# Reciprocal roots of the last batch's attention heads: VectorE Newton steps in place of GpSimd's power

### Which function is being tuned?

```python
# x: 8 batches x 256 tokens x 256, float32
x = layernorm(x + hyena_conv(x))          # stage A: convolution by FFT
x = layernorm(x + fwht_mlp(x))            # stage B: gated MLP, Walsh-Hadamard
x = layernorm(x + attention(x))           # stages C and R
x = layernorm(x + top6_of_64_experts(x) + shared_mlp(x))

def rmsnorm(x):
    return x * lax.rsqrt(mean(x * x, -1) + 1.1920929e-07)
def attention(x):                          # 16 query heads, 4 key heads, width 16
    Q = rmsnorm((x @ Wq) by heads)
    V = (x @ Wv) by heads
    K = rmsnorm(V)                         # keys are the normed values
    ...                                    # softmax over 256 tokens, no masking in effect
    return rmsnorm(y @ Wo)
```

### What does the change do?

For batch 7 alone GpSimd's step C.qv does nothing. VectorE computes the factors itself right after the reduction that makes `ms`, in its own step C.qv: two preparatory operations, one operation on the bits taken as integers, and three Newton steps of three operations each, twelve instructions over 128 x 40 elements. Each waits for the one before it, save the first two, which are independent of each other. Two tiles of 128 x 40 are added. The waits for `c_rs` go away for that batch, and one count of a semaphore changes with it. The loop over the middle batches and all other batches are unaltered.

```diff
--- before.py
+++ after.py
@@ -30,6 +30,7 @@
 ET = E // EPT
 LN_EPS = 1e-5
 RMS_EPS = 1.1920929e-07
+RSQRT_SEED = float(0x5F3759DF)
 TWO_PI = 6.283185307179586
 TWO_PI_HI = 6.28125
 TWO_PI_LO = TWO_PI - TWO_PI_HI
@@ -184,6 +185,8 @@
 
         ms = sb("ms", [P, LT, HQ + HKV])
         rs = sb("rs", [P, LT, HQ + HKV])
+        msh = sb("msh", [P, LT, HQ + HKV])
+        rs2 = sb("rs2", [P, LT, HQ + HKV])
 
 
         qpad = sb("qpad", [P, LT, G, HKV, 2, DH], F32R)
@@ -366,6 +369,9 @@
 
             return bank[(0, 1, 0, 5)[rnd]]
 
+        def at_last(b):
+            return isinstance(b, int) and b == NB - 1
+
         def at_first(b):
             return isinstance(b, int) and b == 0
 
@@ -1220,13 +1226,35 @@
                 ago(dve, "c_rs", b, 2, 2)
                 V.tensor_reduce(ms[:, :, :], sq[:, :, :].rearrange("p t (h d) -> p t h d", d=DH), AX_X, ALU.add)\
                     .then_inc(S["c_ms"], 1)
+                if at_last(b):
+                    c_newton(b, ch)
+
+            def c_newton(b, ch):
+
+                at(dve, "c_ms", b, 1, 1)
+                at(dve, "c_q", b - 1, 2, 2)
+                ch.link(V.tensor_scalar(msh[:, :, :], ms[:, :, :], RMS_EPS, -0.5, ALU.add, ALU.mult))
+                ch.link(V.tensor_scalar(rs2[:, :, :], ms[:, :, :], RMS_EPS, None, ALU.add))
+                ch.settle()
+                ch.link(V.tensor_scalar(rs[:, :, :].bitcast(I32), rs2[:, :, :].bitcast(I32), -0.5, RSQRT_SEED,
+                                        ALU.mult, ALU.add))
+                ch.settle()
+                for _ in range(3):
+                    ch.link(V.tensor_tensor(rs2[:, :, :], rs[:, :, :], rs[:, :, :], ALU.mult))
+                    ch.settle()
+                    ch.link(V.tensor_tensor(rs2[:, :, :], rs2[:, :, :], msh[:, :, :], ALU.mult))
+                    ch.settle()
+                    ch.link(V.scalar_tensor_tensor(out=rs[:, :, :], in0=rs2[:, :, :], scalar=1.5, in1=rs[:, :, :],
+                                                   op0=ALU.add, op1=ALU.mult))
+                    ch.settle()
 
             def c_split(b):
                 ch = chains["C"]
                 at(dve, "c_v", b, 1, 1)
                 ago(dve, "c_qt", b, 1, 1)
                 for t in range(LT):
-                    at(dve, "c_rs", b, t + 1, 2)
+                    if not at_last(b):
+                        at(dve, "c_rs", b, t + 1, 2)
                     heads = bank[3 + t][:, 0:HQ * DH].rearrange("p (h g d) -> p g h d", g=G, d=DH)
                     q = qn[:, t, :].rearrange("p (g h d) -> p g h d", g=G, d=DH)
                     k = kn[:, t, :].rearrange("p (h d) -> p h d", d=DH)
@@ -1574,6 +1602,9 @@
                 keep("B", b, lnB)
 
             def c_rs(b):
+
+                if at_last(b):
+                    return
                 at(pool, "c_ms", b, 1, 1)
                 ago(pool, "c_q", b, 2, 2)
                 for t in range(LT):
@@ -1589,7 +1620,7 @@
                 ago(pool, "c_wod", b, 1, 1)
                 Gp.tensor_tensor(out=rms[:, :], in0=ssq[:, :], in1=rms_eps[:, 0:LT], op=ALU.add)\
                     .then_inc(S["c_pool"], 1)
-                at(pool, "c_pool", b, 2, 2)
+                at(pool, "c_pool", b, 1 if at_last(b) else 2, 2)
                 Gp.tensor_tensor(out=rms[:, :], in0=rms[:, :], in1=mhalf[:, 0:LT], op=ALU.pow).then_inc(S["c_rms"], 1)
 
             def r_rows(b):
```

### Where does the old version spend its time?

The page is one execution under the profiler, slowest core; times in us unless marked ns, Lnnn a source line. Parts: engine busy times, 40 slices in busy tenths (PEclk is TensorE's granted clock), DMA queues, the critical chain, the costliest instruction groups (busy, mean ns, idle before and its releaser), DMA issues.

```text
span 668.8 us, 11043 instructions
## 1 busy us (share of the span) xinstructions
PE 560.5 (84%) x3658; PEld 411.2 (61%) x3658; DVE 428.0 (64%) x1362; ACT 250.8 (37%) x498; POOL 304.8 (46%) x364
## 2 busy tenths in 40 slices
PE   5646978899999998999998999786675699996794
PEld 3435766667767857856856865744324477875462
DVE  3767554837876887886886886545724555554165
ACT  2503403525524533543543543351343455552000
POOL 1152003104204833843852752755862456776464
PEclk9856988999999999999999999899677999999588
DMA  8999960000000110110010010012805556523972
GB/s 338 374 274 311 387 232 1 0 1 1 1 2 0 55 49 0 42 59 0 34 67 0 25 65 1 26 42 100 348 19 174 160 174 192 162 98 109 417 271 69
DMA packets 45143, 78.30 MB, mean 117 GB/s; under 512 B 3941, under 2 KB 35467, under 8 KB 44592
## 3 DMA queue, kind: packets, MB, share of 16 engines
q1 hardware_dynamic: 34848, 55.56, 25.2%
q0 software_dynamic: 7104, 16.98, 7.3%
q10 hardware_dynamic: 3152, 5.26, 2.2%
HBM read 37.09 MB, written 43.98 MB: 121 GB/s over the span
## 4 chain that ended last, share of the span: by engine, by line
PE 57%; DVE 14%; POOL 8%; issue 8%; ACT 8%; DMA 3%; DVEq 0%; POOLq 0%; ACTq 0%
PE ps L766 9%; PE ps L694 8%; PE ps L777 5%; PE ps L1033 4%; ACT store_c L521 4%; PE ps L970 4%; PE ps L823 3%; PE ps L835 3%; PE ps L930 3%; PE ps L946 3%; PE ps L717 2%; POOL xdisp L1623 2%; PE ps L739 2%; PE ps L793 2%; POOL xtok L1552 2%
## 5 line engine op out<-in xcount | busy, mean ns | idle before, releaser
L1623 POOL DMA_INDIRECT xdisp<-send,slots x84 | 86.6, 1031 | 27.3 <-issue 27.3
L521 ACT ACTIVATE store_c<-ps 128x1024 f32<-128x1024 f32 x64 | 62.0, 1021 | 62.0 <-PE ps L823 62.0
L1634 POOL DMA_INDIRECT routed<-mix_gy,mix_where x64 | 62.8, 981 | 39.1 <-issue 26.2
L777 PE MATMUL ps<-w_sb,hT 128*128 128x256 f32 x256 | 62.2, 393 | 2.2 <-DVE hT L1199 2.2
L766 PE MATMUL ps<-x1hi,w13hi 128*128 128x256 f32 x256 | 60.9, 320 | 2.3 <-DVE hT L1199 2.2
L694 PE MATMUL ps<-xT,win 128*128 128x256 f32 (+1 forms) x192 | 54.0, 430 | 8.7 <-DMA win<-in_w_in 3.1
L777 PEld LDWEIGHTS ps<-w_sb,hT 128*128 128x128 f32 x256 | 48.0, 194 | 16.0 <-issue 7.2
L1584 POOL TENSOR_TENSOR rs<-rs,mhalf 128x20 f32<-128x20 f32 x16 | 56.7, 3555 | 0.6
L1559 POOL TENSOR_TENSOR rstdA<-mvA,ln_eps 128x2 f32<-128x2 f32 x8 | 1.6, 195 | 114.6 <-DVE mvA L1107 114.6
L766 PE MATMUL ps<-x1lo,w13hi 128*128 128x256 f32 x256 | 52.4, 287 | 0.0
L766 PE MATMUL ps<-x1hi,w13lo 128*128 128x256 f32 x256 | 52.1, 286 | 0.0
(11 more groups left out here) (238 smaller groups left out, 1225.3 us busy)
## 6 DMA issues: line engine op xcount, KB each, us to landing
routed<-send SPq DMA_DIRECT2D x1, 12288.0 KB, 81.4
mix_wex<-routed SPq DMA_DIRECT2D x7, 1536.0 KB, 10.6
xdisp<-send SPq DMA_DIRECT2D x1, 8832.0 KB, 48.8
mix_gx<-xdisp SPq DMA_DIRECT2D x16, 552.0 KB
mix_wex<-in_wexp SPq DMA_DIRECT2D x1, 6144.0 KB, 20.2
xtok<-in_x SPq DMA_DIRECT2D x1, 2048.0 KB, 18.0
w13raw<-in_w SPq DMA_DIRECT2D x2, 1024.0 KB, 20.6
out<-mix_lnE ACTq DMA_DIRECT2D x8, 256.0 KB, 3.3
```

The source lines that it names most:

```text
L521: nc.scalar.activation(prob[n % 2][:, 2 * p:2 * p + 2, :], ps[:, 3 + 2 * p:5 + 2 * p, :], ACT.Exp)\
L777: last = mm(halves(bank[1])[:, t, :], hT[:, h, t * P:(t + 1) * P], w2_sb[:, h, :], start=h == 0, stop=h == HT - 1)
L1623: Gp.indirect_dma_start(out=xdisp, out_offset=bass.IndirectOffsetOnAxis(ap=to[:, t, k:k + 1], axis=0), in_=row[:, t, :], in_offset=None, b ...
L1634: Gp.indirect_dma_start(out=routed, out_offset=bass.IndirectOffsetOnAxis(ap=where[:, j, i:i + 1], axis=0), in_=gy[:, j % YBUF, i, :], in_o ...
```

### What were the times without the change?

| what | value |
|---|---|
| time, median of 3 runs | 666.33 us (664.48 to 668.22) |
| profiled execution | 671.15 us, its span 668.8 us |
| mean granted TensorE clock | 0.932 |
| PE (matmul) busy | 560.5 us, 84% |
| DVE (VectorE) busy | 428.0 us, 64%, 1362 instructions |
| POOL (GpSimd) busy | 304.8 us, 46%, 364 instructions |
| ACT (ScalarE) busy | 250.8 us, 37% |
| power of the head factors, POOL, all batches | 16 instructions, 56.7 us, mean 3555 ns |
| share of the chain that ended last | PE 57%, DVE 14%, POOL 8%, issue 8%, ACT 8%, DMA 3% |

### What did the forecast say?

The prediction took batch 6's routing, not batch 7's head factors, to set the end, through the message copy, last sends and experts' first load. 666.3 + 2.7 us for the Newton instructions = 669.0 us, range 666.3 to 671.5 us in 8 of 10 cases.

### What happened to the run time?

Run time went up by 0.56%.

| | before | after |
|---|---|---|
| time, median (range) of 17 runs each | 666.64 us (663.15 to 671.44) | 670.30 us (667.02 to 672.32) |
| ratio, 95% interval | | 1.0056 (1.0037 to 1.0074) |
| profiled execution, its span | 671.15 us, 668.8 us | 667.02 us, 665.1 us |
| DVE busy, instructions | 428.0 us, 1362 | 431.6 us, 1374 |
| POOL busy, instructions | 304.8 us, 364 | 298.6 us, 360 |

The change costs 3.7 us (2.5 to 4.9 by the interval). The two profiled executions must not be compared by their spans: here the kernel after is the shorter one, because its execution was its fastest and that of before one of its slowest. Most of that lies behind the stage in question. In the stretch from 600 to 640 us TensorE was granted 0.74 of its clock in the one and 0.91 in the other, in code that the change leaves alone.

The account below looks back on a forecast made before the run.

Parts of the forecast that it names:

- the half per cent that was called the likeliest case: Whole kernel: time within 0.5% of before, chance 0.6; slower by over 0.5% had 0.35, faster by over 0.5% 0.05.
- The 7.1 us leave a queue where they cost nothing, or nearly: GpSimd's two powers for batch 7: removing their 7.1 us gains nothing or nearly, since VectorE waits for no factor there.
- The path through the scores, the exponentials and ScalarE's message copy: Batch 6's norm delays scores, then ScalarE's message copy behind batch 7's exponentials, GpSimd's 12 last sends and experts' first load.
- The price of the instructions, 2.7 us from rows at 0.24 us each: VectorE ahead of batch 6's norm: eleven Newton steps make 2.6 us, plus 0.1 us for the second, 2.7 us.
- Each of these moves by the same amount: From batch 6's norm to the experts' first load, every step moves equally, by 2.7 us.
- strongest way to the other side: Newton operations 0.3 us each, 3.6 us, plus 0.9 us lower clock in experts' stage: 670.8 us; slower by over 0.5%, chance 0.35.
- VectorE shows no wait: At batch 7's factors: a gain needs powers delaying a later send or VectorE by contention; faster by over 0.5%, chance 0.05.

### Why was the prediction nearly right, and where it fell short?

The prediction was 669.0 us, up 0.4%, in a range of 666.3 to 671.5; measured were 670.3 us, up 0.56%. The time lies inside the range, but on the other side of the half per cent that was called the likeliest case (the measured interval, 0.37% to 0.74%, lies across that line).

**Main cause.** The change puts twelve dependent VectorE instructions in front of the norm of batch 6, and that norm begins a chain that ends in the scatter of batch 6's messages, which the experts' first load waits for. The kernel took 3.7 us more, 670.3 against 666.6 us. In its trace the norm begins 2.75 us later, counted from the reduction that makes the sums of squares of batch 7's heads, which both kernels have just ahead of this place. With the same instructions placed behind the norm, where VectorE waits for logits in any case, the ratio to the kernel before was 0.9986 (665.9 us, interval 0.9956 to 1.0016); with the instructions ahead of the norm and GpSimd's power kept, it was 1.0045 (671.1 us, interval 1.0019 to 1.0072).

**"The 7.1 us leave a queue where they cost nothing, or nearly": right.** With power and Newton instructions both left out for the last batch, the ratio to the kernel before was 0.9987 (666.7 us, interval 0.9963 to 1.0011), so a worth of more than 2.5 us is shut out and a small one is not. VectorE came to the factors 3 us after GpSimd had finished the first half of them.

**The path through the scores, the exponentials and ScalarE's message copy: right, and shown.** With that copy alone moved ahead of the exponentials the changed kernel took 667.0 us, 0.9996 of the kernel before on the same chip (0.9966 to 1.0027). Its norm was as late as ever, but GpSimd's last sends began 21.2 us after the reduction, against 24.8 us with the copy in its old place. They then waited for VectorE's last routing step, which was late too, so 21.2 us is the value of before by chance.

**The price of the instructions, 2.7 us from rows at 0.24 us each: right.** They followed one another every 0.21 to 0.24 us and moved the norm by 2.75 us. Six steps in place of three moved it by another 2.09 us, 0.232 us for each of nine instructions.

**"Each of these moves by the same amount": this step failed.** The message copy moved by 3.64 us, 0.9 us more than the norm. The sum put this growth at nothing. The prediction did name 0.9 us for a lower clock after a longer idle stretch of TensorE, but only in its strongest way to the other side, without a row for the size, and in the experts' stage. Here the 0.9 us arose between the norm and the copy, and the first load for the experts came no later than that (3.6 us later than before, as the copy). That the sizes agree is luck. The 0.9 us have two parts:

- About 0.3 us are the transposes right behind the norm. TensorE had been idle 2.12 us ahead of them where no Newton instructions stood in front, and the four took 0.83, 0.67 and 0.67 us; it had been idle 4.88 us or more where they did, and the four took 1.09 us in all four such traces. That is 0.3 us more than in the kernel before, and 0.4 us more than in the other two. The granted clock, microsecond by microsecond, goes with it (columns: stretch; its length; then busy us and instructions of PE, PEld, DVE, ACT, POOL; granted clock; DMA share; GB/s). After the change it falls to half, from 2.4 to 1.2 GHz, while TensorE is idle behind the Newton instructions, before its transposes begin at 469.05:

```profile
466.00:467.00 1.00, 0.00 (x0) 0.00 (x0) 0.86 (x6) 0.00 (x0) 0.00 (x0) 1.00 0.99 384
467.00:468.00 1.00, 0.00 (x0) 0.00 (x0) 0.85 (x5) 0.00 (x0) 0.00 (x0) 0.51 1.04 421
468.00:469.00 1.00, 0.00 (x0) 0.00 (x0) 0.90 (x4) 0.00 (x0) 0.00 (x0) 0.50 1.02 412
469.00:470.00 1.00, 0.95 (x4) 0.71 (x4) 0.23 (x1) 0.00 (x0) 0.61 (x1) 0.50 1.01 402
```

Before the change the transposes, from 468.11 on, had begun when it fell (in the two traces with 0.67 us it stood at 1.00 over all four):

```profile
467.00:468.00 1.00, 0.00 (x0) 0.00 (x0) 1.00 (x3) 0.03 (x1) 0.47 (x2) 1.00 1.04 409
468.00:469.00 1.00, 0.83 (x4) 0.40 (x4) 0.29 (x1) 0.03 (x1) 0.92 (x3) 0.75 1.02 375
```

- About 0.6 us come later, up to batch 7's first scores. The same view of the stretch from 12 to 18 us behind the start of the reduction, first of the kernel before, then of the kernel after, then of the kernel with power and Newton instructions both left out:

```profile
478.82:484.82 6.00, 2.38 (x23) 1.55 (x22) 5.59 (x33) 3.23 (x5) 4.71 (x5) 0.78 0.68 256
```

```profile
477.01:483.01 6.00, 4.73 (x19) 3.50 (x21) 4.98 (x17) 2.27 (x4) 4.56 (x5) 0.50 0.67 250
```

```profile
477.68:483.68 6.00, 2.65 (x18) 1.77 (x21) 5.60 (x33) 3.07 (x5) 3.98 (x5) 0.50 0.68 253
```

Before, TensorE came back to 2.4 GHz in that stretch (mean 0.78) and did the eight instructions of the first scores in 0.74 us; after, it stayed at 0.50 of that, 1.2 GHz, and they took 1.23 us. But with power and Newton instructions both left out it also stayed at 0.50 there and took 1.23 us. This part is therefore not shown to be the change's, as it comes without it too. Between that trace and the trace after, which ran batch 7's scores at the same 0.50, the whole difference arises at the four transposes: ScalarE's copy of their result begins 0.42 us later counted from the norm (1.26 and 1.68 us), and the message copy again 0.42 us later (20.16 and 20.58 us). From norm to last sends it was 20.3, 20.5 and 20.9 us in the three traces with no Newton instructions ahead of the norm, and 21.2, 21.4 and 21.4 us in the three with them and with the message copy in its old place. The means differ by 0.7 us, from three single executions on each side. Whether 0.3 or 0.7 us of slower clock belong to the change stays open. Either way the sum is 3.0 to 3.5 us, within the measured 2.5 to 4.9.

**"VectorE shows no wait", so no gain by contention: not quite.** The prediction saw no contention in the trace before. But one cast of batch 7's queries stretched from 0.29 to 0.71 us beside a GpSimd copy there (the rows stand in the last section). That it did not show in the time has a reason of its own, told there as well.

That the clock follows TensorE's recent activity is also what the Trainium skill says (TensorE: Matmul & The Clock Gate, "What's actually happening": "the default state is throttled, and activity releases the throttle"). The transposes agree with it: 1.09 us for four after 4.88 us or more of idle time, 0.67 to 0.83 us after 2.12 us.

### What carries over to other kernels?

Before work is moved from a slow engine to a fast one, look at whether anyone waited for the slow one, and at what stands behind the new work in the fast engine's queue: here 7.1 us off GpSimd were worth nothing that could be measured, and 2.6 us on VectorE cost 3.7 us, because the routing of another batch queued behind them. The same work a few instructions later, in a wait that VectorE has in any case, cost nothing that could be measured. When a delay starts on a chain that feeds TensorE, count a few tenths of a microsecond for its slower clock after the longer idle stretch, and look on the chain for the one step that stands behind foreign work for no reason: moving a 0.63 us copy ahead of it brought the changed kernel back to the time of before. Whether the same move would have made the kernel before faster was not tried: its last routing step ended 3.0 us before the last sends began.

### What did the runs show of the hardware that was not expected?

Beside a GpSimd copy two short VectorE instructions took more than twice their time. Before the change, the first cast of the queries ran beside GpSimd's copy of `lnC`, which the powers had pushed that late:

```profile
475.50 0.60 POOL L1568 COPY xtok<-lnC 128x512 f32<-128x512 f32 x1
475.55 0.71 DVE L1239 CAST qpad<-store_q 128x256 fp32r<-128x256 f32 x1
...
477.72 0.29 DVE L1239 CAST qpad<-store_q 128x256 fp32r<-128x256 f32 x1
```

It is the only one of the 16 such casts of that trace above 0.33 us; one that ran at 426.73 us, beside GpSimd's power, took 0.29 us.

With the Newton instructions behind the norm, the one on integer bits met the same copy and took 0.49 us against 0.18 us in the kernel after (copy and instruction, timeline of that kernel):

```profile
465.12 0.61 POOL L1596 COPY xtok<-lnC 128x512 f32<-128x512 f32 x1 [1.15 <-DVE lnC L1120]
465.28 0.49 DVE L1237 TENSOR_SCALAR rs<-rs 128x40 int32<-128x40 int32 x1
```

The Trainium skill says that GpSimd's SBUF interfaces are shared with VectorE, with contention for VectorE instructions in a two-port mode or with two SBUF inputs (GPSIMD Engine Reference, "Specifications"). The rows of these two fit that, as both instructions ended at or just after the copy's end (476.26 and 476.10, 465.77 and 465.73); in which mode the two ran no trace here shows.

The cast is the one thing that the removal of the power gave back, 0.42 us, and it did not reach the time. For the first of the two tiles TensorE was still busy with the shared experts' matmuls, and the queries' transposes waited for it. For the second tile the transposes did begin sooner where power and Newton instructions were both left out, 11.69 us after the reduction against 12.13 us before. But the granted clock over them was 0.50 against 1.00, the four took 1.05 us against 0.66 us, and ScalarE's copy of the transposed queries began at 13.21 us against 13.06 us.

Two independent VectorE instructions of 128x40 began 0.10 us apart (465.86 and 465.96), while dependent ones, each with a wait on the one before, began 0.21 to 0.24 us apart.
